# Batch normalisation, ELU and the second attention layer's product with the features on the partitions

**Profiler page.** One profiled execution on the slowest core, in us unless ns is written; L12 is line 12 of the kernel. 1 busy time (PEld: TensorE's weight loads), 2 busy tenths in 40 slices (PEclk: granted clock), 3 DMA queues, 4 the chain that ended last, 5 costly groups with the idle time before them and its releaser, 6 DMA issues. The chain is left out here.

```text
span 3648.0 us, 57736 instructions
## 1 busy us (share of the span) xinstructions
PE 2757.1 (76%) x12229; PEld 1944.2 (53%) x12230; DVE 2422.9 (66%) x8324; ACT 930.5 (26%) x2685; POOL 1876.5 (51%) x1968
## 2 busy tenths in 40 slices
PE   0992577776777777787968888747788773899999
PEld 0220333443434333443756666636666662899998
DVE  8998777776655555686677777766666666444446
ACT  0993333333100000121323333322111112322222
POOL 0000677776377777100067777704777771566640
PEclk9996899999777777798978888867888886799999
DMA  1000433334333333200033444403333332001131
GB/s 72 0 0 3 127 106 107 107 107 98 95 105 107 106 106 107 45 0 0 25 100 109 111 111 111 107 8 94 107 107 108 107 107 48 14 13 25 25 9 38
DMA packets 113196, 262.83 MB, mean 72 GB/s; under 512 B 36795, under 2 KB 55797, under 8 KB 112629
## 3 DMA queue, kind: packets, MB, share of 16 engines
q0 software_dynamic: 89088, 229.12, 25.3%
q1 hardware_dynamic: 23924, 31.54, 2.5%
HBM read 242.68 MB, written 17.85 MB: 71 GB/s over the span
## 5 line engine op out<-in xcount | busy, mean ns | idle before, releaser
L662 POOL DMA_INDIRECT g<-table_dram,graph_src x832 | 790.0, 949 | 685.0 <-SPq L640 432.2
L722 PE MATMUL sum<-g,oh 128*128 128x257 f32 x1664 | 648.2, 483 | 296.0 <-issue 94.8
L1129 PE MATMUL sum<-g,oh 128*128 128x260 f32 (+2 forms) x2240 | 642.0, 440 | 214.0 <-DVE oh L1045 110.1
L1129 PEld LDWEIGHTS sum<-g,oh 128*128 128x128 f32 x2240 | 467.2, 235 | 332.7 <-DVE oh L1045 133.6
L722 PEld LDWEIGHTS sum<-g,oh 128*128 128x128 f32 x1664 | 298.6, 219 | 588.6 <-issue 272.5
L681 DVE TENSOR_TENSOR acc<-acc,sum 128x257 f32 x832 | 352.1, 423 | 382.1 <-PE sum L722 360.5
L984 POOL DMA_INDIRECT g<-heads_dram,graph_src x416 | 404.8, 973 | 131.8 <-issue 91.1
L984 POOL DMA_INDIRECT g<-head_dram,graph_src x416 | 404.0, 971 | 131.1 <-issue 93.5
L1003 DVE TENSOR_TENSOR acc<-acc,sum 128x260 f32 (+1 forms) x832 | 352.5, 424 | 35.5 <-PE sum L1129 13.8
L1061 ACT COPY ohT<-flip 128x512 f32<-128x512 f32 x280 | 162.8, 582 | 715.3 <-PE flip L1091 715.3
L1101 PEld LDWEIGHTS look<-edm,ohT 128*128 128x128 f32 x2240 | 321.5, 208 | 39.8 <-issue 17.8
(11 more groups left out here) (361 smaller groups left out, 3891.2 us busy)
## 6 DMA issues: line engine op xcount, KB each, us to landing
g<-table_dram,graph_src POOLq DMA_INDIRECT x832, 2.8
table_dram<-table SPq DMA_DIRECT2D x26, 260.0 KB, 2.4
g<-heads_dram,graph_src POOLq DMA_INDIRECT x416, 2.8
g<-head_dram,graph_src POOLq DMA_INDIRECT x416, 2.8
g<-router_dram,router_src POOLq DMA_INDIRECT x288, 2.3
w<-in_w SPq DMA_DIRECT2D x8, 512.0 KB
heads_dram<-table SPq DMA_DIRECT2D x13, 272.0 KB, 2.2
head_dram<-table SPq DMA_DIRECT2D x13, 261.0 KB, 2.6
```

Source lines behind the costliest of these rows:

```text
L662: nc.gpsimd.indirect_dma_start(out=g[:, k % RING, :], out_offset=None, in_=c.dram, in_offset=bass.IndirectOffsetOnAxis(ap=slots.src[:, k:k ...
L722: nc.tensor.matmul(total[:, u % 4, 0:W], oh[:, u, :], g[:, u, 0:W], start=True, stop=True).then_inc(c.summed.sem, 1)
L1129: nc.tensor.matmul(total[:, u, 0:W], oh[:, k % RING, :], g[:, k % RING, 0:W], start=True, stop=True).then_inc(c.summed.sem, 1)
```

**Timings so far.**

| | us |
|---|---|
| median of three runs | 3644.58 (3643.05 to 3645.76) |
| profiled execution, own time | 3649.84 |
| its span | 3648.0 |
| last addition of the first attention's sums ends | 2387.48 |
| division by the divisors (L1330, VectorE, 4 instructions) | 7.29 |
| first sum over the nodes (L1374, TensorE) begins, ends | 2397.65, 2410.70 |
| second sum (L1374) begins, ends | 2414.05, 2426.79 |
| last exponential of batch normalisation (L1364) ends | 2451.78 |
| first ELU of `gat_rows` (L1269) begins | 2456.33 |
| last small exponential of `gat_rows` (L1283) ends | 2489.76 |
| next block's first instruction (L751) begins | 2493.00 |
| VectorE's three evictions of one tile (L1276, L1277, L1279), mean each | 0.425, 0.149, 0.148 |
| ScalarE's two small exponentials of one tile (L1282, L1283), mean each | 0.206, 0.193 |

**Task.**

```python
h = gat_conv(x, src, dst, W0, a_src0, a_dst0, b0, concat=True)   # sums divided by z per head, then + b0
mu = h.mean(axis=0); var = ((h - mu) ** 2).mean(axis=0)            # over the nodes
h = gamma0 * (h - mu) / jnp.sqrt(var + 1e-5) + beta0
h = jax.nn.elu(h)
h = gat_conv(h, src, dst, W1, a_src1, a_dst1, b1, concat=False)   # begins with h @ W1, es = h@W1·a_src1, ed likewise
```

**Modification.** The divided sums are transposed at once, group by group of four tiles, into `ht[128 features, 2, 3328 nodes]`. The mean and the variance are then taken by VectorE's statistics instruction along each partition; bias, gamma and beta become a scale and a shift per partition. GpSimd computes `line = scale*h + shift`; ScalarE computes `relu(-line)` from `ht` and then `exp(-that)`; VectorE forms the ELU from both, in place in `ht`, and TensorE multiplies it as it stands. The fold of the attention vectors and the column of ones go to GpSimd and ScalarE in the same block. The three rows `gb0`, `gamma0`, `beta0` leave the broadcast load and come as a [128, 6] tensor, the sixth load at the start. Removed from `gat_layer` is the whole block with `bnrow`, `held` and `bnsum`, shown above.

```diff
-        ("as0", D), ("ad0", D), ("gb0", D), ("gamma0", D), ("beta0", D), ("as1", D), ("ad1", D), ("gb1", D),
+        ("as0", D), ("ad0", D), ("as1", D), ("ad1", D), ("gb1", D),
...
-            dve.wait_ge(c.opened, 16 * 5)
+            dve.wait_ge(c.opened, 16 * 6)
...
-def gat_rows(nc, c, w, cols, table, dram, from_elu=False, keep=None):
+def gat_rows(nc, c, w, cols, table, dram, keep=None):
...
-            if from_elu:
-                return nc.vector.scalar_tensor_tensor(a, table[:, t, 0:D], -1.0, c.acc[:, t, 0:D], ALU.add, ALU.max)
...
+def norm_rows(nc, c, cols, table, dram):
+    assert cols.heads == 1
+    KH, QT = 2, 4
+    groups = [(g, min(g + QT, T)) for g in range(0, T, QT)]
+    span = lambda g: slice(groups[g][0] * P, groups[g][1] * P)
+    n = len(groups)
+    w = c.gw1
+    divided_at, flip_at, flat_at, expo_at, line_at, ready_at, prod_at, taken_at, scaled_at, stored_at = (
+        s.base for s in (c.rows_in, c.flipped, c.feature_major, c.expo, c.weighted, c.ready, c.product, c.taken, c.scaled, c.stored))
+    line = c.acc[:, :, :].rearrange("p t f -> p (t f)")[:, 0:KH * T * P].rearrange("p (k n) -> p k n", k=KH)
+    with (
+        nc.sbuf_tensor("hT", [P, KH, T * P], F32) as ht, nc.sbuf_tensor("elu", [P, 2, KH, QT * P], F32) as e,
+        nc.sbuf_tensor("bnz", [P, T, HEADS], F32) as rz, nc.sbuf_tensor("bnst", [P, KH, n, 6], F32) as st,
+        nc.sbuf_tensor("bnmv", [P, KH, 2], F32) as mv, nc.sbuf_tensor("bnc", [P, 8, KH], F32) as q,
+        nc.sbuf_tensor("folded", [P, 2, 2, D], F32) as f, nc.sbuf_tensor("bounded1", [P, T], F32) as bounded,
+        nc.psum_tensor("hflip", [P, 2, KH, 512], F32) as flip, nc.psum_tensor("hprod", [P, 2, 512], F32) as prod,
+        nc.Block() as block,
+    ):
+        dev, sc, sh, nsc, nsh, off = (q[:, i, :] for i in range(6))
+        b0, gamma, beta = (c.feat[:, i * KH:(i + 1) * KH] for i in range(3))
+        @block.vector
+        def _(dve):
+            v = Steps(dve, c.dve_step)
+            nv = nc.vector
+            v.do(nv.reciprocal(rz[:, :, :], c.acc[:, :, D:D + HEADS]))
+            for t0, t1 in groups:
+                part = c.acc[:, t0:t1, 0:D].rearrange("p t (h c) -> p t h c", h=HEADS)
+                nv.tensor_tensor(part, part, rz[:, t0:t1, :].unsqueeze(3).broadcast_to([P, t1 - t0, HEADS, D // HEADS]),
+                                 ALU.mult).then_inc(c.rows_in.sem, 1)
+            for g, (t0, t1) in enumerate(groups):
+                for k in range(KH):
+                    dve.wait_ge(c.feature_major.sem, flat_at + KH * g + k + 1)
+                    v.did(nv.bn_stats(st[:, k, g, :], ht[:, k, t0 * P:min(t1 * P, NODES)]))
+            v.wait()
+            for k in range(KH):
+                v.did(nv.bn_aggr(mv[:, k, :], st[:, k, :, :]))
+            c.variance = v.at + v.n
+            v.wait()
+            v.do(nv.tensor_tensor(off, mv[:, :, 0], b0, ALU.add))
+            v.did(nv.tensor_tensor(off, b0, off, ALU.subtract))
+            dve.wait_ge(c.act_step.sem, c.act_step.base + 2 * KH + 1)
+            v.do(nv.reciprocal(dev, dev))
+            v.do(nv.tensor_tensor(sc, dev, gamma, ALU.mult))
+            v.did(nv.tensor_scalar(nsc, sc, -1.0, None, ALU.mult))
+            v.do(nv.tensor_tensor(sh, off, sc, ALU.mult))
+            v.do(nv.tensor_tensor(sh, sh, beta, ALU.add))
+            v.did(nv.tensor_scalar(nsh, sh, -1.0, None, ALU.mult))
+            c.coefficients = v.at + v.n
+            def elu(g):
+                for k in range(KH):
+                    dve.wait_ge(c.expo.sem, expo_at + KH * g + k + 1)
+                    dve.wait_ge(c.weighted.sem, line_at + KH * g + k + 1)
+                    size = (groups[g][1] - groups[g][0]) * P
+                    nv.scalar_tensor_tensor(ht[:, k, span(g)], e[:, g % 2, k, 0:size], -1.0, line[:, k, span(g)], ALU.add,
+                                            ALU.max).then_inc(c.ready.sem, 1)
+            def take(t):
+                dve.wait_ge(c.product.sem, prod_at + t + 1)
+                v.did(nv.tensor_copy(table[:, t, 0:D], prod[:, t % 2, 0:D]))
+                v.did(nv.tensor_copy(table[:, t, cols.raw:cols.raw + 2], prod[:, t % 2, D:D + 2]))
+                nv.tensor_scalar(bounded[:, t:t + 1], prod[:, t % 2, D:D + 1], NEAR, None, ALU.min).then_inc(c.taken.sem, 1)
+            elu(0)
+            for g in range(n):
+                if g + 1 < n:
+                    elu(g + 1)
+                for t in range(*groups[g]):
+                    take(t)
+            v.end()
+        @block.gpsimd
+        def _(pool):
+            p = Steps(pool, c.pool_step)
+            for i, name in enumerate(("as1", "ad1")):
+                p.did(nc.gpsimd.tensor_tensor(f[:, i, :, :], w[:, :, 0:D], mid(row(c.rows, name), 2), ALU.mult))
+            p.did(nc.gpsimd.memset(table[:, :, D:D + 1], 1.0))
+            c.weighed = p.at + p.n
+            pool.wait_ge(c.dve_step.sem, c.coefficients)
+            for g in range(n):
+                for k in range(KH):
+                    nc.gpsimd.tensor_scalar(line[:, k, span(g)], ht[:, k, span(g)], sc[:, k:k + 1], sh[:, k:k + 1], ALU.mult,
+                                            ALU.add).then_inc(c.weighted.sem, 1)
+            p.end()
+        @block.scalar
+        def _(act):
+            a = Steps(act, c.act_step)
+            act.wait_ge(c.pool_step.sem, c.weighed)
+            for i in range(2):
+                for k in range(KH):
+                    a.did(nc.scalar.activation(f[:, i, k, :], f[:, i, k, :], ACT.Identity, accum_out=w[:, k, D + i:D + i + 1]))
+            c.folded = a.at + a.n
+            for g, (t0, t1) in enumerate(groups):
+                for k in range(KH):
+                    act.wait_ge(c.flipped.sem, flip_at + KH * g + k + 1)
+                    nc.scalar.copy(ht[:, k, span(g)], flip[:, g % 2, k, 0:(t1 - t0) * P]).then_inc(c.feature_major.sem, 1)
+            act.wait_ge(c.dve_step.sem, c.variance)
+            a.did(nc.scalar.activation(dev, mv[:, :, 1], ACT.Sqrt, bias=c.eps[:, 0:1]))
+            act.wait_ge(c.dve_step.sem, c.coefficients)
+            def low(g):
+                size = (groups[g][1] - groups[g][0]) * P
+                if g >= 2:
+                    act.wait_ge(c.ready.sem, ready_at + KH * (g - 1))
+                for k in range(KH):
+                    a.did(nc.scalar.activation(e[:, g % 2, k, 0:size], ht[:, k, span(g)], ACT.Relu, scale=nsc[:, k:k + 1],
+                                               bias=nsh[:, k:k + 1]))
+                for k in range(KH):
+                    a.wait(back=KH - 1 - k)
+                    ins = nc.scalar.activation(e[:, g % 2, k, 0:size], e[:, g % 2, k, 0:size], ACT.Exp, scale=-1.0)
+                    ins.then_inc(c.expo.sem, 1)
+            def after(t):
+                act.wait_ge(c.taken.sem, taken_at + t + 1)
+                nc.scalar.activation(table[:, t, cols.e:cols.e + 1], bounded[:, t:t + 1], ACT.Exp)
+                nc.scalar.activation(table[:, t, cols.e + 1:cols.e + 2], bounded[:, t:t + 1], ACT.Exp, scale=0.2).then_inc(c.scaled.sem, 1)
+            low(0)
+            low(1)
+            for g in range(n):
+                if g + 2 < n:
+                    low(g + 2)
+                for t in range(*groups[g]):
+                    after(t)
+            a.end()
+        @block.tensor
+        def _(pe):
+            for g, (t0, t1) in enumerate(groups):
+                pe.wait_ge(c.rows_in.sem, divided_at + g + 1)
+                if g >= 2:
+                    pe.wait_ge(c.feature_major.sem, flat_at + KH * (g - 1))
+                for k in range(KH):
+                    for t in range(t0, t1):
+                        ins = nc.tensor.transpose(flip[:, g % 2, k, (t - t0) * P:(t - t0 + 1) * P], c.acc[:, t, k * P:(k + 1) * P],
+                                                  c.ident[:, :])
+                    ins.then_inc(c.flipped.sem, 1)
+            pe.wait_ge(c.act_step.sem, c.folded)
+            for g in range(n):
+                pe.wait_ge(c.ready.sem, ready_at + KH * (g + 1))
+                for t in range(*groups[g]):
+                    if t >= 2:
+                        pe.wait_ge(c.taken.sem, taken_at + t - 1)
+                    for k in range(KH):
+                        ins = nc.tensor.matmul(prod[:, t % 2, 0:D + 2], ht[:, k, t * P:(t + 1) * P], w[:, k, :], start=(k == 0),
+                                               stop=(k == KH - 1))
+                    ins.then_inc(c.product.sem, 1)
+        @block.sync
+        def _(sp):
+            sp.wait_ge(c.pool_step.sem, c.weighed)
+            for i in range(T // 2):
+                sp.wait_ge(c.scaled.sem, scaled_at + i * 2 + 2)
+                sp.dma_start(dram.rearrange("(t p) f -> p t f", p=P)[:, i * 2:i * 2 + 2, :],
+                             table[:, i * 2:i * 2 + 2, 0:cols.row]).then_inc(c.stored.sem, 16)
+            sp.wait_ge(c.stored.sem, stored_at + 16 * (T // 2))
...
-    with (
...
-    fold(nc, c, c.gw1, D, 1, "as1", "ad1")
```

(25 more changed lines are left out.)

**Estimate beforehand.** The prediction took the changed stage as a chain with no other work beside it: 21 us for the first part and 34 for the second bring 105.5 us to about 55, a gain of 50, so 3594 us, range 3580 to 3614.

**Effect.** The kernel now needs 1.1% less time.

The changed kernel takes 3603.49 us (median of four runs, 3601.94 to 3605.82) where the kernel before took 3645.17 us on the same chip: a ratio of 0.9887, 95% interval 0.987 to 0.9904, or 41.7 us less. The stage from the last addition of the first attention to the next block took 105.5 us and now takes 57.5 us, 48.0 us less.

The account below looks back on a forecast made before the run.

Parts of the forecast that it names:

- The stage is a chain, and what it loses the kernel loses.: Last addition to next block's first instruction, 105.5 us: no other work runs beside it, so the kernel loses what it loses.
- Statistics and coefficients, 21 us: First part: reciprocal and division about 8.5 us, statistics about 9, mostly behind the division, aggregates and small operations about 4.
- Second part: The 26 tiles after the coefficients: ScalarE about 23 us, VectorE about 24, TensorE 27; with start and end 34 us.
- three engines so close will couple: 28 us: Second part's 26 tiles: ScalarE, VectorE and TensorE, at about 23, 24 and 27 us, couple to 28 us.
- The start at the low clock: Second part: TensorE, having idled, takes 1.93 us per tile for the first few, at most 1.04 at full clock.
- First ELU, 3 us: Second part: 3 us more until the first ELU, added to the 28 us of the coupled engines.
- the end, 3.3: End of the second part: 3.3 us from the last exponential to the next block.
- the two that were counted: Two borders between blocks that the change was said to remove from the stage.
- GpSimd, 0.6 to 1.2 us per line, hidden: Second part: GpSimd's 13 lines at 0.6 to 1.2 us each, hidden behind the other engines.
- The rival: Second part: GpSimd's two-operand lines near 7 us each, 13 outlasting 90 us; kernel slower, about 3660 us; chance of slower 0.02.

**Why the prediction was right, and where it was off.**

The time fell as forecast and into the range, with 41.7 us gained where 50 were forecast. Errors of both signs met in that number: the statistics came 1.8 us sooner than forecast, the products with their ELU took 4.0 longer, and some 6 us that the stage lost do not show in the time.

**Main cause.** The stage between the last addition of the first attention and the next block went from 105.5 to 57.5 us. 23.4 us of it are the statistics: the coefficients are there 19.2 us after the last addition instead of 42.6. Two things make that up. The new algebra, put alone into the kernel with the nodes on the partitions (no bias and centring passes, sums and squares in one sweep, the division cut by tiles so that the sums start sooner), brings them to 31.5 us and the whole kernel from 3650.5 to 3638.5 us. The rest, 12.4 us, needs the features on the partitions: the 100 products with ones, which still took 24.0 us there, become 52 transposes, mostly under the division, and 14 statistics instructions of 7.4 us, and the row arithmetic on 256 columns becomes arithmetic on 2. Another 18.2 us are the scaling, shifting and exponential passes, 21.7 us on VectorE's path before, of which 3.5 are left ahead of the first ELU. With all ELU groups put ahead of the products the stage grew by 9.9 us, so the overlap itself is worth about 10 us of them. That the other 8 come from fewer passes spread over three engines is read from the traces; no run shows it alone. The fold of the attention vectors and its borders, 4.6 us of their own before, are worth less than that: with the fold put back on VectorE ahead of the division, the stage grew by 1.8 us.

**"The stage is a chain, and what it loses the kernel loses."** The first half held: no other work moved into the stage, and the next block's first gather still comes 5.5 us after its first instruction (5.4 before). The second half missed by some 6 us: 48.0 us in the stage, 44.3 between the two traced spans, 41.7 between the medians, where the interval of the ratio allows 35.0 to 47.4. The traced execution of the kernel before, 3649.84 us, lies above all four runs of its median. The unchanged parts differ between executions: the first attention's gathers, in code that is the same, took 530.3 us from first to last issue in the trace before and 535.1 in the one after, and 530.0 to 531.9 in the four kernels of the experiments; from the end of the stage to the end of the program it is 1155.0 us before, 1157.2 after and 1156.0 to 1159.3 in those four. Those are spreads between single executions. But the changed kernel with ELU ahead, with the fold apart and with four buffers also gained 2.7 to 4.7 us less in their medians than their stages did, which their intervals still allow, while the kernel with the new algebra on the old layout fell short by 0.5 us only. So a small steady cost of the changed kernel elsewhere isn't excluded. No run tells the two apart, and this stays open.

**Statistics and coefficients, 21 us.** Measured 19.2. The order held, with the statistics behind the division, but the terms missed on both sides. The statistics took 7.4 us where about 9 were counted, and the aggregates and small operations 2.0 where about 4 were. Until the division ended 9.8 us passed where 8.5 were counted: the division took 8.68 us instead of 7.29, because GpSimd's fold runs beside it; with the fold on VectorE ahead of it, it took 7.50.

**Second part, "three engines so close will couple: 28 us".** This is the term that was mis-sized: from the first ELU to the last exponential of a tile it took 32.0 us. The work of each engine was near what had been counted (TensorE busy for 27.5 us of 27 counted, VectorE 22.0 of 24, ScalarE 21.1 of 23); the coupling between them was named, but given 1 us above the longest of the three. TensorE and VectorE pass two product buffers to and fro, TensorE stands still while VectorE does the ELU of the next group, and a group of four tiles takes 4.33 us. With four buffers it took 3.48, the whole part 28.2 us, which is the forecast's figure, and the stage 3.4 us less. The start at the low clock, which the sum had named, cost its part: TensorE had stood still for 13.3 us since its last transpose, its granted clock was 0.50 from 2408.2 to 2415.6 us, the lower of its two levels, 1.2 GHz, and 0.93 on the average from there to 2440, and the first four tiles took 7.0 us where later ones took 4.33.

**First ELU, 3 us, and the end, 3.3.** Measured 3.5 and 2.8. Of the 3.5, 1.28 us are a load of ScalarE's table between the first `Relu` and the first `Exp`, on the path, which the sum had not named. Three borders between blocks went, not the two that were counted; they were 0.31, 0.60 and 0.32 us without work.

**GpSimd, 0.6 to 1.2 us per line, hidden.** It took 0.92 us per 512 columns, done at 2420.3 us of a stage that ends at 2446.6. The rival, in which it took 7 us per line and made the kernel slower, did not come about.

**What to carry to other kernels.**

When a reduction over rows has to feed a scale per column, look at what comes next: if the data are transposed for a product anyway, transposing first turns the reduction into one instruction per piece, the scale into an operand per partition, and leaves the loop of products without transposes. Price the algebra and the layout apart, since about half of what the statistics gained here (11 of 23 us) could be had without changing the layout. In a loop where one engine alternates between making the input of TensorE and taking its output, count the product buffers: two made TensorE stand still in each group, four did not.

**What the runs showed of the hardware.**

- VectorE and GpSimd slowed each other. Of the division's six pieces of 1024 columns the first two took 1.42 and 2.20 us, with GpSimd's fold at work until 2392.64 us, and the four behind them 1.21 us each; with the fold ahead of the division all six took 1.22 us; a pair of ELU operations took 1.49 us while GpSimd made its lines and 1.28 us after it had ended. GpSimd's own 14 lines took 11.98 us, and 14.86 us in the kernel in which VectorE's ELU operations came without products between them. The group of these six in the kernel with the fold ahead of the division (in the changed kernel it has 8.1 us busy and a mean of 1410 ns):

```profile
L1326 DVE TENSOR_TENSOR acc<-acc,bnz 128x1024 f32<-128x1024 f32 x6 | 6.9, 1217 | 0.0
```

  The Trainium skill, in GPSIMD Engine Reference, section 1 (Specifications), says that GpSimd shares its SBUF interfaces with VectorE and contends with VectorE instructions that have two SBUF inputs. The traces agree: the division and the ELU operation both have two, and the statistics, with one input, ran with GpSimd idle, so of that case no run here shows anything. VectorE's copies of TensorE's results, which read nothing from SBUF, took 0.41 to 0.42 us beside GpSimd and after it.
- An activation with scale and bias from per-partition operands cost more than one with constants: 799 ns for 512 columns of `Relu` against 614 ns for the exponential of the same width. The sum had taken 0.57 us for both. The Trainium skill, in ScalarE: Activation LUTs, section "What ACT_TABLE_LOAD costs", gives about 93 ns for each such operand; two make 186 ns by this estimate, and the trace shows a difference of 185.
- A product of GpSimd with two tensor inputs took 1670 ns on the average of two for 512 columns, partly beside VectorE's division, where VectorE had taken 692 for the same product in the kernel before; its line with one tensor input and two per-partition operands took 924 ns.
